# First layer's attention weights: head blocks by half partitions, two groups in flight, high parts on another engine

**Trace summary.** The page is one execution under the profiler, slowest core; times in us unless marked ns, Lnnn a source line. Parts: engine busy times, 40 slices in busy tenths (PEclk is TensorE's granted clock), DMA queues, the critical chain, the costliest instruction groups (busy, mean ns, idle before and its releaser), DMA issues.

```text
span 3030.7 us, 38710 instructions
## 1 busy us (share of the span) xinstructions
PE 2436.2 (80%) x14604; PEld 1725.2 (57%) x14610; DVE 1751.6 (58%) x2922; ACT 1043.9 (34%) x1618; POOL 1540.5 (51%) x912
## 2 busy tenths in 40 slices
PE   2674899699799999658747659996978999995685
PEld 2662555488555555358546435546865555553574
DVE  4477555556555556565646674546565555556566
ACT  1122344122344444244512224441223444444344
POOL 2431678411477788425134136872226778782340
PEclk9987999699899999879857789996989999997798
DMA  3000000200000000000220010002100000000020
GB/s 102 20 1 13 27 3 3 84 16 29 20 8 13 6 8 3 11 11 5 49 86 2 1 32 8 3 3 84 42 16 13 10 6 12 2 3 11 11 53 29
DMA packets 101270, 64.88 MB, mean 21 GB/s; under 512 B 21113, under 2 KB 100320, under 8 KB 100832
## 3 DMA queue, kind: packets, MB, share of 16 engines
q1 hardware_dynamic: 101088, 62.47, 7.3%
HBM read 60.36 MB, written 2.10 MB: 21 GB/s over the span
## 4 chain that ended last, share of the span: by engine, by line
PE 70%; DVE 18%; ACT 5%; issue 3%; POOL 2%; DMA 1%; SPq 1%; DVEq 0%; PEldq 0%; POOLq 0%; ACTq 0%
PE PA L1399 13%; PE PA L1384 7%; PE PB L1384 7%; PE PTV L1349 4%; PE PTV L230 4%; PE PA L230 4%; PE PTV L231 4%; PE PTV L232 4%; PE PA L231 4%; PE PA L232 4%; PE PB L230 3%; DVE neg_max_parts L1767 3%; PE PB L232 2%; PE PB L231 2%; DVE stats L294 2%
## 5 line engine op out<-in xcount | busy, mean ns | idle before, releaser
L1224 POOL TENSOR_TENSOR p_sum<-p_sum,p 128x1024 f32<-128x1024 f32 x280 | 666.2, 2379 | 149.7 <-ACT p L1689 132.5
L1767 DVE TENSOR_REDUCE neg_max_parts<-PTV 128x2 f32<-128x1024 f32 x368 | 451.2, 1226 | 416.9 <-PE PTV L1349 416.8
L1399 PE MATMUL PA<-p,v 128*64 128x512 f32 (+1 forms) x1728 | 422.0, 603 | 6.3 <-ACT o_raw L1670 6.3
L1689 ACT ACTIVATE p<-PA 128x1024 f32<-128x1024 f32 x192 | 197.1, 1027 | 478.7 <-PE PA L1384 475.2
L1399 PEld LDWEIGHTS PA<-p,v 128*64 128x64 f32 (+1 forms) x1728 | 107.2, 136 | 180.1 <-issue 131.5
L1349 PE MATMUL PTV<-k_hi,q_hi 64*128 64x512 f32 x736 | 172.1, 463 | 34.0 <-DVE neg_max_parts L1767 33.9
L1689 ACT ACTIVATE p<-PB 128x1024 f32<-128x1024 f32 x192 | 196.2, 1022 | 2.3 <-PE PB L1384 2.3
L1785 DVE RECIPROCAL inv_sums<-PB 128x256 f32<-128x256 f32 x88 | 150.6, 1734 | 29.1 <-PE PB L1406 29.1
L394 PE MATMUL PA<-ident,XN 128*128 128x128 f32 x168 | 43.0, 436 | 152.8 <-DVE XN L364 152.8
L1349 PEld LDWEIGHTS PTV<-k_hi,q_hi 64*128 64x128 f32 x736 | 71.2, 188 | 151.1 <-issue 95.0
L1224 POOL TENSOR_TENSOR p_sum<-p,p 128x1024 f32<-128x1024 f32 x48 | 113.8, 2371 | 64.6 <-ACT p L1689 64.6
(11 more groups left out here) (561 smaller groups left out, 7269.6 us busy)
## 6 DMA issues: line engine op xcount, KB each, us to landing
experts_raw<-in_L_ffn_w_dram SPq DMA_DIRECT2D x48, 256.0 KB, 4.0
experts_raw<-in_L_ffn_w_dram SPq DMA_DIRECT2D x12, 512.0 KB, 6.0
X<-in_x_dram SPq DMA_DIRECT2D x3, 1024.0 KB, 8.6
qk_raw<-in_L_xattn_Wq_dram SPq DMA_DIRECT2D x24, 128.0 KB, 2.2
prep_raw<-in_L_xattn_Wk_dram SPq DMA_DIRECT2D x16, 128.0 KB, 2.3
prep_raw<-in_L_xattn_Wv_dram SPq DMA_DIRECT2D x16, 128.0 KB, 2.3
prep_raw<-in_L_xattn_WqT_dram SPq DMA_DIRECT2D x16, 128.0 KB, 2.2
prep_raw<-in_L_xattn_Wo_dram SPq DMA_DIRECT2D x16, 128.0 KB, 2.4
```

Source lines behind the costliest of these rows:

```text
L1224: pool.tensor_tensor(PS[g % 2][:], first, PR[s % R][:], ALU.add).then_inc(add_p, 1)
L1399: ins = pe.matmul(OB[ROWS[hd], :], V[n // 2 % 2][0:kk, c, (n % 2) * P + hd * DH:(n % 2) * P + (hd + 1) * DH], PR[s % R][0:kk, hd, :], star ...
L1689: act.activation(PR[s % R][:], src, ACT.Exp).then_inc(ex, 1)
L1767: dve.tensor_reduce(NMX[g % 2][:, i % 2, :, i // 2], both, AX.X, ALU.max, negate=True).then_inc(m_red, 1)
```

**Old kernel.**

- median of 3 runs: 3027.77 us
- the profiled execution: its time / its span: 3032.45 / 3030.7 us
- PE, DVE, ACT, POOL busy, share of the span: 80%, 58%, 34%, 51%
- first pass, 58 to 119 us (61 us): PE, DVE, ACT, POOL busy: 46.34, 21.88, 13.88, 27.22 us
- granted clock, 58 to 119 us / 1540 to 1610 us (second pass): 1.00 / 0.50
- second pass: first matmul of the products of three successive groups: 1573.19, 1580.15, 1587.10 us
- second pass: copies of the last group's products begin: 1608.49 us

**Task.**

```python
qh = heads_split(q @ Wq); kh = heads_split(k @ Wk); vh = heads_split(v @ Wv)   # DIM 256, INNER 1024
attn = softmax(einsum('bhid,bhjd->bhij', qh, kh) * scale)                     # masked
out = einsum('bhij,bhjd->bhid', attn, vh).transpose(0, 2, 1, 3).reshape(b, n, h * d) @ Wo + bo
```

**Change tried.** For the attention with four weight pieces (the first layer): K and V of a group's two heads are written directly into blocks by half partitions (head 0 in partitions 0 to 63, head 1 in 64 to 127), straight from PSUM, high part by ACT and low part by DVE. The rest of the blocks is set to zero once a pass, by POOL. The blocks are double, and so are the banks of the products, where the two halves of a product lie side by side, so that one instruction copies both. TensorE's order becomes: keys and values of 0 and 1, then products of g, keys and values of g + 2. The weights' high parts are made by ACT, the low parts stay with POOL.

```diff
+                if n_parts == 4:
+                    BH = [sb(f"kv_blocks_hi{k}_{i}", [P, 2, 2, JP], F32R) for i in range(2)]
+                    BL = [sb(f"kv_blocks_lo{k}_{i}", [P, 2, 2, JP], F32R) for i in range(2)]
...
             def load_group(sp, g):
                 if g >= 2:
-                    sp.wait_ge(split, (g - 1) * 2)
+                    sp.wait_ge(split, g - 1 if has_wo else (g - 1) * 2)
...
+            HALVES = [slice(0, DH), slice(DH, P)]
+            A_OF = [BANKS[0], BANKS[3]]
+            VW_OF = [BANKS[1], BANKS[4]]
+            def two(bank):
+                return bank[:, 0:2 * w].rearrange("p (c j) -> p c j", c=DC)
+            def kv_rows(g, hd):
+                return KVBANK[g % 2][:, 0:2 * P].rearrange("p (i j) -> p i j", i=2)[HALVES[hd], :, 0:JP]
+            def high_group(act, g):
+                act.wait_ge(raw_in[g % 2], (g // 2 + 1) * (16 * n_parts))
+                if g >= 3:
+                    act.wait_ge(a_ps, g - 2)
+                    act.wait_ge(split, g - 2)
+                act.activation(wh[g % 3][:], raw[g % 2][:], ACT.Copy).then_inc(split_hi, 1)
+            def low_group(pool, g):
+                pool.wait_ge(split_hi, g + 1)
+                if g >= 3:
+                    pool.wait_ge(a_ps, g - 2)
+                pool.tensor_tensor(wl[g % 3][:], raw[g % 2][:], wh[g % 3][:].bitcast(F32), ALU.subtract
+                                   ).then_inc(split, 1)
...
                 pool.wait_ge(rows_done[before], DT)
+                if has_wo:
+                    for t in (*BH, *BL):
+                        ins = pool.memset(t[:].bitcast(F32), 0.0)
+                    ins.then_inc(mask_steps, 1)
+                    return
...
 # GpSimd, prep
+                if has_wo:
+                    for g in range(groups):
+                        low_group(pool, g)
+                    return
...
 # TensorE, prep
-                    pe.wait_ge(split, g * 2 + 2)
+                    pe.wait_ge(split, g + 1 if has_wo else g * 2 + 2)
                     if g >= 2:
-                        pe.wait_ge(blocks, (g - 1) * 2)
+                        if has_wo:
+                            pe.wait_ge(blocks_lo, 2 * (g - 1))
+                        else:
+                            pe.wait_ge(blocks, (g - 1) * 2)
...
+                def products(g):
+                    pe.wait_ge(blocks_lo, 2 * (g + 1))
+                    if g >= 2:
+                        pe.wait_ge(vw_copied, g - 1)
+                        pe.wait_ge(a_lo, g - 1)
+                    h_, l_ = wh[g % 3], wl[g % 3]
+                    for c in range(DC):
+                        e = slice(c * P, (c + 1) * P)
+                        for part_, i, bank in ((2, 0, A_OF[g % 2]), (3, 1, VW_OF[g % 2])):
+                            ins = mm3(pe, bank[:, c * w:(c + 1) * w], h_[:, part_, e], l_[:, part_, e],
+                                      BH[g % 2][:, i].rearrange("p h j -> p (h j)"),
+                                      BL[g % 2][:, i].rearrange("p h j -> p (h j)"), True, True)
+                    ins.then_inc(a_ps, 1)
...
+                    keys_values(0)
+                    keys_values(1)
+                    for g in range(groups):
+                        products(g)
+                        if g + 2 < groups:
+                            keys_values(g + 2)
...
 # VectorE, prep
+                def blocks_low(g):
+                    for hd in range(2):
+                        dve.wait_ge(blocks_hi, 2 * g + hd + 1)
+                        rows = BL[g % 2][HALVES[hd], :, hd, :]
+                        dve.tensor_tensor(rows, kv_rows(g, hd), BH[g % 2][HALVES[hd], :, hd, :].bitcast(F32),
+                                          ALU.subtract).then_inc(blocks_lo, 1)
+                if has_wo:
+                    blocks_low(0)
+                    for g in range(groups):
+                        if g + 1 < groups:
+                            blocks_low(g + 1)
+                        dve.wait_ge(a_hi, g + 1)
+                        dve.tensor_tensor(ALo[:, :, g * w:(g + 1) * w], two(A_OF[g % 2]),
+                                          AHi[:, :, g * w:(g + 1) * w].bitcast(F32), ALU.subtract).then_inc(a_lo, 1)
...
 # ScalarE, prep
+                def blocks_high(g):
+                    act.wait_ge(kv_ps, g + 1)
+                    if g >= 2:
+                        act.wait_ge(a_ps, g - 1)
+                    for hd in range(2):
+                        act.activation(BH[g % 2][HALVES[hd], :, hd, :], kv_rows(g, hd), ACT.Copy).then_inc(blocks_hi, 1)
+                if has_wo:
+                    act.wait_ge(mask_steps, 5)
+                    high_group(act, 0)
+                    high_group(act, 1)
+                    blocks_high(0)
+                    high_group(act, 2)
+                    for g in range(groups):
+                        if g + 1 < groups:
+                            blocks_high(g + 1)
+                        act.wait_ge(a_ps, g + 1)
+                        act.activation(AHi[:, :, g * w:(g + 1) * w], two(A_OF[g % 2]), ACT.Copy).then_inc(a_hi, 1)
+                        act.activation(VWT[:, :, g * w:(g + 1) * w], two(VW_OF[g % 2]), ACT.Copy).then_inc(vw_copied, 1)
+                        if g + 3 < groups:
+                            high_group(act, g + 3)
```

More of the change, by code:

```diff
@@ L451, in context_attention @@
             split = signal(prep + "_weights_split")
+            split_hi = signal(prep + "_weights_hi")
             kv_ps = signal(prep + "_kv_ready")
@@ L458, in context_attention @@
             a_lo = signal(prep + "_products_lo")
+            vw_copied = signal(prep + "_vw_copied")
             vw_ps = signal(prep + "_vw_transposed")
@@ L558, in body @@
                     ins.then_inc(a_ps, 1)
-                group_loop(pe, body)
-                if has_wo:
-                    pe.wait_ge(a_lo, groups)
+                def products(g):
[11 more added lines that the diff above has]
+                    ins.then_inc(a_ps, 1)
+                if has_wo:
+                    keys_values(0)
[4 more added lines that the diff above has]
+                            keys_values(g + 2)
+                else:
+                    group_loop(pe, body)
+                if has_wo:
+                    pe.wait_ge(vw_copied, groups)
                 pe.wait_ge(a_hi, groups)
@@ L598, in body @@
                     ins.then_inc(a_lo, 1)
-                group_loop(dve, body)
+                def blocks_low(g):
[12 more added lines that the diff above has]
+                                          AHi[:, :, g * w:(g + 1) * w].bitcast(F32), ALU.subtract).then_inc(a_lo, 1)
+                else:
+                    group_loop(dve, body)
                 for n in range(HJC // 2):
@@ L624, in body @@
                     ins.then_inc(a_hi, 1)
-                group_loop(act, body)
+                def blocks_high(g):
[4 more added lines that the diff above has]
+                        act.activation(BH[g % 2][HALVES[hd], :, hd, :], kv_rows(g, hd), ACT.Copy).then_inc(blocks_hi, 1)
+                if has_wo:
+                    act.wait_ge(mask_steps, 5)
[11 more added lines that the diff above has]
+                            high_group(act, g + 3)
+                else:
+                    group_loop(act, body)
                 for n in range(HJC // 2):
```

**After the run.** Faster: a run takes 0.66% less time than it did.

The changed kernel takes 3004.74 us (median of 4 runs, 3002.41 to 3007.53) against 3026.66 us for the kernel before in the same measurement; the ratio is 0.9934 with a 95% interval of 0.9921 to 0.9947. The profiled execution took 3003.77 us (span 3002.0 us). The time lies in the forecast range and 1.8 us under the predicted 3006.5; 1.1 us of that is the median of the kernel before, which the forecast took as 3027.77.

What follows compares the result with a forecast made beforehand. The chain of copies, blocks and splits between products held groups 6.95 us apart; off TensorE's path, matmuls take 16 x 2.56 = 41 us. With the tail, 10.8 us a pass, 21.5 in all: 3006.5 us, range 2998 to 3015.

Steps and rivals of the forecast that it cites:

- makes the start later: Preparation's start: ACT makes the first high part only after the norm's copies (end 61.23); keys of group 0 near 64.8 us.
- TensorE's need: Matmuls of one group in the preparation: 12 of products in 2.56 us, 24 with keys and values about 5.1 us.
- the first keys at 64.8 us: Keys of group 0 in the first pass start near 64.8 us, after the norm's copies and POOL's 2.35 us.
- the end of the last products at 106.3 us: First pass: 16 x 2.56 = 41 us of matmuls end at 105.8, at 106.3 with half a microsecond more; before, 116.7.
- a hiccup of half a microsecond: Allowance in the first pass's preparation, moving the end of its matmuls from 105.8 to 106.3 us.
- the ring of three weight buffers: What could bind instead: ACT's copies 1.0 and high part 1.05, POOL's low part 2.35, about 4.6 us, under TensorE's 5.1.
- The tail behind the last products: Stretch after the preparation's last product matmuls: gives another 0.4 us of gain in a pass.
- 6.95 us for the distance of all groups: Kernel before, preparation: successive groups' products start 6.95 us apart (74.44 and 81.39); second pass the same period.
- The strongest way to slower: Split, keys and products one behind the other, 9.7 us; each pass loses some 22 us less the tail, 3065 us; slower 0.03.

**Why the prediction was right.**

**The main cause.** In the kernel before, TensorE had to wait for a chain on other engines between the products of any two groups of the first layer's weight preparation. That chain was longer than the matmuls that could run meanwhile; in the changed kernel it no longer is. TensorE's own work for a group is 24 matmuls, 5.12 us, and the groups were 6.95 us apart (the last two 5.95 and 5.64). After the products of a group, TensorE has 12 matmuls of keys and values (2.56 us) to fill the time; the chain before took 4.4 us (four copies, two low parts, two block writes, two splits). These waits came to 12.6 us in the first pass, and all are gone: in the changed kernel the groups are 5.12 us apart in both passes. Against that, the first products begin 2.3 us later behind the norm. A pass, from the norm's rows to the copies of the last group's products, fell from 60.6 to 49.8 us, 10.8 us each. The measured gain is 21.9 us.

**What in the change carries it.** The largest single piece of the chain was one DVE subtraction of 1.64 us, which takes 0.32 us when POOL is not subtracting at the same time. Timeline of the kernel before, first pass (start us, us, engine, line, instruction, idle before it and its releaser):

```profile
78.58 2.35 POOL L492 TENSOR_TENSOR prep_wl<-prep_raw,prep_wh 128x1024 fp32r<-128x1024 f32 x1
78.69 0.31 DVE L587 TENSOR_TENSOR k_blocks<-PTV,head_mask 128x156 f32<-128x156 f32 x1
79.47 1.64 DVE L591 TENSOR_TENSOR k_blocks_lo<-k_blocks,k_blocks_hi 128x156 fp32r<-128x156 f32 x1 [0.23 <-ACT k_blocks_hi L615]
81.03 0.31 DVE L591 TENSOR_TENSOR v_blocks_lo<-v_blocks,v_blocks_hi 128x156 fp32r<-128x156 f32 x1
```

DVE began it at 79.47 us and ended it at 81.11, just after POOL's subtraction (78.58 to 80.93). When POOL's subtraction was left out of the kernel before from the fourth group on, the groups came to 5.64 us apart and the kernel to 3012.0 us: 1.3 of the 1.83 us by which a group exceeded TensorE's work was this wait, the other half microsecond the rest of the chain. The kernel before shows the same by itself: before its last two groups POOL has nothing left to subtract, the same DVE instruction takes 0.32 us, and the last distance is 5.64 us. The Trainium skill, "SBUF — State Buffer", "Who interferes with whom", says that a DVE instruction with two SBUF inputs contends with a GpSimd instruction that reads SBUF, and that the port pair which the two share is an exclusive lock. The trace agrees: the stretched subtraction has two SBUF inputs, started 0.89 us after POOL's and ended 0.18 us after it. The next one, from SBUF too, came when POOL had ended and took 0.31 us. With one input in PSUM nothing was stretched: beside POOL the mask product above took 0.31 us in the kernel before, and in the changed kernel two block subtractions took 0.67 us together, as long as with POOL idle:

```profile
85.08 2.37 POOL L513 TENSOR_TENSOR prep_wl<-prep_raw,prep_wh 128x1024 fp32r<-128x1024 f32 x1 [2.75 <-ACT prep_wh L507]
86.12 0.67 DVE L670 TENSOR_TENSOR kv_blocks_lo<-PTV,kv_blocks_hi 64x156 fp32r<-64x156 f32 x2 [1.88 <-ACT kv_blocks_hi L714]
```

```profile
68.30 0.67 DVE L670 TENSOR_TENSOR kv_blocks_lo<-PTV,kv_blocks_hi 64x156 fp32r<-64x156 f32 x2 [5.95 <-ACT kv_blocks_hi L714]
```

The change has two remedies, and either alone is nearly enough. With the blocks in the new form (written from PSUM by halves) but one set of blocks and banks, the groups stayed 5.12 us apart and only the last group waited, 1.93 us: 2.0 us a pass, 3009.7 us. With the old form (mask product, split from SBUF) but two sets, the first pass took the same 49.81 us, and the stretched subtractions were still there (1.28 us for two beside POOL, 0.56 without) but nobody waited for them; 3007.1 us. The 2.4 us between this kernel and the changed one are not in its preparation, and lie within the spread of its four runs (3003.2 to 3009.4). So the gain isn't the sum of the two: each removes the same wait, and the second set adds only the last group, 2 us a pass. The prediction had both in one step and gave neither a price of its own.

**ScalarE's part brings no time.** The prediction said that it makes the start later, since ACT comes to the first high part only after the norm's copies. With the high parts on POOL again the kernel took 3001.5 us, and a pass was 1.05 us shorter. Counted from the norm's rows, the first keys and values started 1.95 us earlier; 0.9 us of it was lost again waiting for the second group's split.

**Point by point.** The prediction put TensorE's need at 5.1 us a group: 5.12. It put the first keys at 64.8 us: 65.06, in an execution whose norm came 0.41 us later, so 0.15 us early. It put the end of the last products at 106.3 us, with a hiccup of half a microsecond for which it gave no reason: the copies behind them began at 106.34, or 105.93 less the later norm; there was no hiccup. It gave the ring of three weight buffers (the time after the products until a freed buffer holds new split weights) 4.6 us; from ACT's first copy (83.30) to POOL's end (87.45) it took 4.15 us, the copies 0.75 of it where 1.0 was said, and TensorE never waited for it. The tail behind the last products became 0.5 us shorter (1.60 to 1.10) where 0.4 was said. All this gives 11.3 us a pass up to the first matmul of the scores (79.02 to 67.72 us after the norm), 22.6 us for both, where 21.5 was forecast and 21.9 measured. The half microsecond of hiccup, and the tail, are the small terms that were off. The prediction took 6.95 us for the distance of all groups, but its sum goes by the ends of the passes and doesn't need this. The strongest way to slower, a ring that does not decouple, did not come about. Its 3065 us do not follow from the stated 22 us a pass, which are eight groups and would give over 3070; with the seven distances between eight groups it is about 3065.5.

**The distance of the profiled executions.** The spans of the two profiled executions (before and after) are 28.7 us apart, 6 us more than the preparation gives. The rest lies in stages that the change does not touch, and these vary from one execution to another: between the same two norms, the stretch of the third layer's attention in the first pass took 521.2 us before and 518.5 after, but 521.5 us with one set of blocks and 519.0 us with the high parts on POOL. The attention behind the preparation neither lost nor gained: from the first matmul of the scores to the next norm it took 76.55 us before and 76.56 after.

**What stays open.** The chain without the stretch took 3.1 us in the kernel before and 2.05 us in the new form with one set; how much of this the merged copies bring and how much the blocks straight from PSUM was not tried apart. That the wait of 0.45 us a group that is left in the kernel before without POOL's subtraction is handovers and small copies was read from the chain, not tried piece by piece. A kernel with the high parts on POOL and the zeroing of the blocks moved off its way (POOL spends 1.2 us on it there, just before the first split) was not tried.

**What to carry to other kernels.**

For each round of a pipelined loop, compare two lengths: the chain on the other engines and the busiest engine's own work that can run meanwhile. As soon as the chain is the shorter one (here 2.05 against 2.56 us), more buffers bring nothing but the iterations at the end that have no work left to hide it. If in the trace a DVE instruction with two SBUF operands is stretched and ends with a GpSimd instruction, have it read one operand from PSUM or take it off the path; here either removed nearly all of the loss. And before moving work to an engine with free time, look at when that engine becomes free for the first piece.

**What the runs showed of the hardware.**

The granted clock (TensorE's clock as a share of full speed) made no difference to this stage. In the changed kernel it fell to 0.50 (1.2 GHz) in the first pass, where the kernel before had 1.00 (2.4 GHz). TensorE had waited 4.5 us for the first split weights, until 65.06 us, and the stretch that holds most of this wait has 0.81 (columns: stretch, length, busy time and instructions of PE, weight loads, DVE, ACT and POOL, granted clock, DMA share and rate):

```profile
58.00:62.00 4.00, 3.00 (x14) 2.60 (x13) 2.64 (x5) 2.87 (x6) 1.25 (x4) 1.00 0.00 0
62.00:66.00 4.00, 0.94 (x5) 0.94 (x5) 0.36 (x1) 1.52 (x2) 3.34 (x2) 0.81 0.00 0
66.00:70.00 4.00, 4.00 (x21) 4.00 (x20) 0.64 (x2) 1.65 (x3) 1.32 (x1) 0.50 0.87 213
```

The kernel with the old form of the blocks and two sets had 1.00 throughout, behind the same wait of 4.46 us, so the wait alone does not decide it; why one clock fell and the other did not stays open:

```profile
62.00:66.00 4.00, 1.20 (x6) 1.20 (x6) 0.10 (x1) 1.26 (x2) 3.60 (x2) 1.00 0.01 2
80.00:106.00 26.00, 26.00 (x122) 25.83 (x122) 10.78 (x25) 9.38 (x23) 9.15 (x4) 1.00 0.16 46
```

Both took 49.81 us for the pass and 0.213 us for a matmul with its weight load, whether it moved 78 or 156 columns. The pace hangs on neither the clock nor the columns moved, so it probably is that of the weight loads, which is inferred, not tried. The Trainium skill, "TensorE: Matmul & The Clock Gate", "LDWEIGHTS (loading the stationary operand)", gives the loading of 128 columns as 128 / 1.2 = 107 ns; here the pairs of load and matmul on these fp32 parts came at twice that. No run times such a load by itself, so the measured pace is what to reckon with.
